# Packing the raw up weights by head, and double buffers in the expert stage

## The chip, the cores and the metric

The kernel runs on one core of a Trainium2 chip. Its engines are TensorE (PE, with its weight loads shown as PEld), VectorE (DVE), ScalarE (ACT), GpSimd (POOL) and SyncE (SP). SP issues the plain transfers, POOL the indirect ones (gathers and scatters by a list of row numbers). The metric is the device time of one execution in microseconds (us), lower being better; a figure without a unit in the text below is in us.

## The reference, cut to what matters

A cross attention layer and a mixture of experts follow each other, in float32, on 32 x 128 = 4096 tokens of 512 features.

```python
kv_c = kv @ W_kvc;  q_c = q @ W_dq                      # 128 and 192 wide
q_nope = heads(q_c @ W_uq); k_nope = heads(kv_c @ W_uk); v = heads(kv_c @ W_uv)   # 16 heads of 128
q_rope, k_rope = rope(q_c @ W_qr), rope(kv_c @ W_kr)
attn = softmax(masked((q_nope . k_nope + q_rope . k_rope) * scale))
x = x + heads_out(attn @ v) @ W_o
logits = layernorm(x) @ w_gate                          # 8 experts, the best 2 of each token
out_e = (silu(xs @ wi_0[e]) * (xs @ wi_1[e])) @ wo[e]   # on the tokens of expert e
x = x + sum over the 2 experts of weight * out_e
```

The kernel never forms keys and values by head. It folds the up weights once: for each head `A = W_uq W_uk^T` (a query is multiplied by it and meets the latent of the keys directly) and `Bo = W_uv W_o` (the latent result goes to the output directly).

## The kernel before

Float32 products are made of three passes in a rounded type: each operand is split into a high part (written by ACT) and a low part (the rest, written by DVE), and the helper `three` (lines 613 to 615) multiplies high by high, high by low and low by high. So nearly every result in a PSUM bank is first read by ACT, then by DVE, and the bank is free when DVE is done.

**Prologue.** SP loads the constants, the first tokens and all weights of the attention. PE turns and projects the first group, and folds the weights in between: `fold_up(h)` makes A of head h (two matmuls, lines 628 and 629; bank names `wa0` to `wa15`), `fold_out(h)` makes Bo (line 637; `wb0` to `wb15`). `absorbed(i)` multiplies the queries by A of the heads 2i and 2i+1 (`qa0` to `qa7`). Six banks are handed round in the order of the list PRO_NAMES; ACT and DVE empty them in the order of PRO_SPLITS. The raw weights `ukT`, `uqT`, `uvT` and `wo_r` lie in the place that the finished `Bo_hi` and `Bo_lo` take later. The order is written out by hand, the same on PE, ACT and DVE: all `fold_up`, then all `fold_out`, with the `qa` in between. On DVE, `constants()` and two `mask` calls (from line 1473) stand among them.

**Body.** 16 groups of two rows go through attention, in a loop of 15 and a last one. The diff doesn't touch it.

**Expert stage.** Tokens are sorted by expert into 72 tiles of 128 rows, handled as 36 pairs; s is 0 or 1 within a pair. Each pair takes these steps:

- POOL: `pick` copies the row numbers of a tile into `idg[s]` (line 1865), `fetch` gathers the rows into `xg[s]` (line 1870). `gather_next(i)` does so for pair i+2. `add(n)` copies the row numbers of a finished tile into `ids[s]` (line 1897) and scatters `ysb[s]` into the output, adding to it (line 1904).
- PE: `up` (24 matmuls), `turn_tokens` of the next pair (8 transposes, line 941), `down` of the pair before (12 matmuls), `turn_inner` (4 transposes, line 974).
- ACT: the activation, the high parts, and the high part of the tile's output weights.
- DVE: the gate product, low parts, `scaled(n)` (result times routing weight into `ysb[s]`, line 1738), the low part `wo_lo` of the output weights (line 1727). In the first pairs `split` also splits an expert's input weights `wi` (line 1497).

There is one `xg`, `ysb`, `idg` and `ids` for each s. So `scaled(n)` waits until the scatter before has landed, `fetch` waits until PE has turned the rows there, and the copy of row numbers in `add(n)` waits for the landing as well:

```python
dve.wait_ge(y_added[s], n * 16)               # in scaled(n), line 1737
pool.wait_ge(xt_full[s], i + 2)               # in gather_next(i), line 1888
pool.wait_ge(y_added[s], n * 16)              # in add(n), ahead of the copy
hold(pool, y_added[1 - s], other)             # in add(n), ahead of the scatter
```

The last of these keeps two scatters that may name the same row apart. Its value `other` comes from a table: a tile of the same expert as its neighbour may go at once, the first tile of an expert (and a filler tile at the end) waits until the scatter just before it, in the other slot, has landed. POOL works strictly in program order, so what waits there holds up all that stands behind it. PE, DVE and POOL each run a loop with one pair per iteration (PE: lines 991 and 993).

Of the kernel before, what the change touches and what calls it, by code (L numbers as in the profile page):

```python
# [29 lines left out]
P = 128  # L30
# [12 lines left out]
HQ = 4  # L43
# [9 lines left out]
PAIRS = TILES // 2  # L53
WI = 2 * DC * 2 * M
# [59 lines left out]
class Splits:  # L114
# [20 lines left out]
PRO_NAMES = """x0 x1 kv qc kvc wa0 wa1 qr00 qr01 wa2 wa3 krt wa4 qt00 qr10 wa5 qt01 qr11 wa6 qt10 wa7 wa8  # L135
    qt11 wa9 qa0 wa10 qa1 wa11 qa2 wa12 wa13 qa3 wa14 wa15 qa4 wb0 qa5 wb1 qa6 wb2 qa7 wb3 wb4 wb5 wb6 wb7
    wb8 wb9 wb10 wb11 wb12 wb13 wb14 wb15""".split()
PRO_SPLITS = """wkvc ctx wdq x0 x1 kv qc kvc wqr0 wqr1 wa0 wa1 wa2 wa3 krt wa4 qt00 wa5 qt01 wa6 qt10 wa7 wa8
    qt11 wa9 qa0 wa10 qa1 wa11 qa2 wa12 wa13 qa3 wa14 wa15 qa4 wb0 qa5 wb1 qa6 wb2 qa7 wb3 wb4 wb5 wb6 wb7
    wb8 wb9 wb10 wb11 wb12 wb13 wb14 wb15""".split()  # L140
# [23 lines left out]
def xattn_moe_program(nc, x, ctx, itok, W_kvc, W_dq, W_uq, W_qr, W_uk, W_kr, W_uv, W_o,  # L164
# [5 lines left out]
    with top:  # L170
# [163 lines left out]
        xg = [sb(f"xg{s}", [P, D], F32) for s in range(2)]  # L334
# [7 lines left out]
        ysb = [sb(f"ysb{s}", [P, D], F32) for s in range(2)]  # L342
        idg = [sb(f"idg{s}", [P, 1], I32) for s in range(2)]
        ids = [sb(f"ids{s}", [P, 1], I32) for s in range(2)]
# [15 lines left out]
        w_uv = [sem(f"w_uv{i}") for i in range(NQ)]  # L360
# [66 lines left out]
        N_SMALL, N_UP = 4, 2  # L427
# [54 lines left out]
        def _(sp):  # L482
# [13 lines left out]
            def load_up(i):  # L496

                n = slice(i * HQ, (i + 1) * HQ)
                sp.dma_start(ukT[:, n, :], W_uk.rearrange("(h p) n -> p h n", p=HD)[:, n, :]).then_inc(w_up[i], 16)
                sp.dma_start(uqT[:, n, :], W_uq.rearrange("(h p) n -> p h n", p=HD)[:, n, :]).then_inc(w_up[i], 16)  # L500

            def load_out(i):

                n = slice(i * HQ, (i + 1) * HQ)
                sp.dma_start(uvT[:, n, :], W_uv.rearrange("(h p) n -> p h n", p=HD)[:, n, :]).then_inc(w_uv[i], 16)
                sp.dma_start(wo_r[:, 4 * i:4 * i + 4, :],
                             W_o.rearrange("(h p) n -> p h n", p=HD)[:, 4 * i:4 * i + 4, :]).then_inc(w_o[i], 16)
# [102 lines left out]
        def _(pe):  # L610
# [12 lines left out]
            def fold_up(h):  # L623

                if h % HQ == 0:
                    pe.wait_ge(w_up[h // HQ], 16 * N_UP)
                o = wait_free(pe, U_PRO, f"wa{h}", 0)
                pe.matmul(o[:, 0:P], uqT[:, h, 0:P], ukT[:, h, :], start=True, stop=True)
                fill(U_PRO, f"wa{h}", pe.matmul(o[:, P:2 * P], uqT[:, h, P:2 * P], ukT[:, h, :], start=True, stop=True))

            def fold_out(h):

                if h % HQ == 0:
                    pe.wait_ge(w_uv[h // HQ], 16)
                    pe.wait_ge(w_o[h // HQ], 16)
# [51 lines left out]
            def absorbed(u, r, i):  # L687
# [9 lines left out]
                fill(u, f"qa{i}", ins)  # L697

# [214 lines left out]
            for i in range(3):  # L913
                fold_up(i + 9)
                absorbed(u, 0, i)
            for i in (3, 4):
                fold_up(2 * i + 6)
                fold_up(2 * i + 7)
                absorbed(u, 0, i)
            for i in (5, 6, 7):  # L920
                fold_out(i - 5)
                absorbed(u, 0, i)
            for h in range(3, H):
                fold_out(h)
# [11 lines left out]
            def turn_tokens(s, n):  # L936
# [3 lines left out]
                for c in range(DC):  # L940
                    ins = pe.transpose(X_BANK[s][:, c * P:(c + 1) * P], xg[s][:, c * P:(c + 1) * P], ident)
# [35 lines left out]
            def pair(i, wait_weights, first=False):  # L977
                up(i, wait_weights)
                for s in range(2):
                    turn_tokens(s, i + 2)  # L980
# [7 lines left out]
            turn_tokens(0, 1)  # L988
            turn_tokens(1, 1)
# [9 lines left out]
        def _(act):  # L999
# [154 lines left out]
            folded_up(0)  # L1154
            folded_up(1)
            folded_up(2)
            folded_up(3)
            act.wait_ge(kz_ready, 2)
            keys_turned(u, 0)
            folded_up(4)  # L1160
            rotary(u, 0, 0, 0)
            folded_up(5)
            rotary(u, 0, 0, 1)
            folded_up(6)
            rotary(u, 0, 1, 0)
            folded_up(7)
            folded_up(8)
            rotary(u, 0, 1, 1)
            for i in range(3):
                folded_up(i + 9)  # L1170
                absorbed(u, 0, i)
            for i in (3, 4):
                folded_up(2 * i + 6)
                folded_up(2 * i + 7)
                absorbed(u, 0, i)
            for i in (5, 6, 7):
                folded_out(i - 5)
                absorbed(u, 0, i)
            for h in range(3, H):
                folded_out(h)  # L1180
# [53 lines left out]
        def _(dve):  # L1234
# [375 lines left out]
            folded_up(4)  # L1610
            rotary_low(hs, u, 0, 0, 0)
            rotary(u, 0, 0, 1, 0)
            folded_up(5)
            rotary_low(hs, u, 0, 0, 1)
            rotary(u, 0, 0, 1, 1)
            folded_up(6)
            rotary_low(hs, u, 0, 1, 0)
            folded_up(7)
            folded_up(8)
            rotary_low(hs, u, 0, 1, 1)  # L1620
            for i in range(3):
                folded_up(i + 9)
                absorbed(hs, u, 0, i)
            for i in (3, 4):
                folded_up(2 * i + 6)
                folded_up(2 * i + 7)
# [4 lines left out]
            for i in (5, 6, 7):  # L1631
                folded_out(i - 5)
                absorbed(hs, u, 0, i)
            for h in range(3, H):
                folded_out(h)
# [94 lines left out]
            def scaled(n):  # L1730
# [3 lines left out]
                for s in range(2):  # L1734
                    dve.wait_ge(y_full[s], n)

                    dve.wait_ge(y_added[s], n * 16)
                    dve.tensor_scalar(ysb[s][:, :], Y_BANK[s][:, :], listed[:, bass.ds(cols[s], 1), 1].bitcast(F32),  # L1738
                                      None, ALU.mult).then_inc(y_done[s], 1)

            def pair(i, first=False):
# [6 lines left out]
                if not first:  # L1748
                    scaled(i)
# [5 lines left out]
            split(EARLY)  # L1755
            pair(0, first=True)
            with dve.Fori(1, E - EARLY) as i:
                split(i + EARLY)
                pair(i)
            with dve.Fori(E - EARLY, PAIRS) as i:  # L1760
                pair(i)
            scaled(PAIRS)


        @block.gpsimd
        def _(pool):
# [94 lines left out]
            def pick(t, s, before):  # L1861

                wait(pool, x_got[s], before)
                col = pool.value_load(col_of[0:1, bass.ds(t, 1)], min_val=0, max_val=PADCOL)  # L1864
                pool.tensor_copy(idg[s][:, :], listed[:, bass.ds(col, 1), 0]).then_inc(idg_ready, 1)  # L1865

            def fetch(s, order):

                hold(pool, idg_ready, order)
                pool.indirect_dma_start(xg[s][:, :], None, xn2_rows,  # L1870
                                        bass.IndirectOffsetOnAxis(ap=idg[s][:, 0:1], axis=0)).then_inc(x_got[s], 16)

            def gather(t, s, before, order):
                pick(t, s, before)
                fetch(s, order)

            for s in range(2):
                gather(s, s, 0, s + 1)
            for s in range(2):
                pool.wait_ge(xt_full[s], 1)  # L1880
                gather(2 + s, s, 16, s + 3)

            def gather_next(i):
                for s in range(2):
                    pick(i * 2 + (4 + s), s, i * 16 + 32)
                for s in range(2):

                    pool.wait_ge(xt_full[s], i + 2)  # L1888
                    fetch(s, i * 2 + (s + 5))

            def add(n):

                for s in range(2):
# [3 lines left out]
                    pool.tensor_copy(ids[s][:, :], listed[:, bass.ds(col, 1), 0]).then_inc(ids_ready[s], 1)  # L1897
                for s in range(2):
# [3 lines left out]

                    hold(pool, y_added[1 - s], other)
                    pool.indirect_dma_start(out, bass.IndirectOffsetOnAxis(ap=ids[s][:, 0:1], axis=0), ysb[s][:, :],  # L1904
                                            None, compute_op=ALU.add).then_inc(y_added[s], 16)

            gather_next(0)
            with pool.Fori(1, PAIRS) as i:  # L1908
                gather_next(i)
                add(i)  # L1910
            add(PAIRS)
# [10 lines left out]
def laid_out(name, a):  # L1922
# [5 lines left out]
    if name in ("L0_xattn_W_uk", "L0_xattn_W_uv"):  # L1928
        return a.T

    if name == "L0_xattn_W_uq":
        return np.concatenate([a, a[P:QC]], 0).T
# [24 lines left out]
```

## Time and profile before

| | us |
|---|---|
| median of 3 runs (1678.9 to 1681.71) | 1681.38 |
| profiled execution, its own time | 1690.58 |
| its span | 1688.8 |
| PE busy in the span | 1569.4 (93%) |
| DVE busy | 1169.5 (69%) |
| ACT busy | 752.9 (45%) |
| POOL busy | 488.8 (29%) |

The span is cut in three by what is going on: the prologue to about 70, the body to about 1277, and the expert stage to the end. Busy times are those of the whole; matmuls overlap, so a PE that is busy all the time need not be at its peak. Names of lines are those of the code printed above.

### The profile page before, as it was taken

What the parts mean: (1) busy time and instruction counts of PE and PEld (TensorE: products, weight loads), DVE (VectorE), ACT (ScalarE), POOL (GpSimd) and SP (SyncE); (2) the same over time, 40 slices, a digit from 0 to 9 for tenths busy, and PEclk for the clock granted to TensorE, in tenths of its full rate; (3) what the DMA queues carried; (4) which work ended last, traced back from release to release, by engine and by line L of the source; (5) the groups of instructions that cost most, each with busy time, mean ns of one, the idle gap of its engine ahead of it and who ended that gap; (6) DMA issues with size and microseconds to landing.
All of it is one profiled execution on the core that took longest, in us unless ns stands there. A gap on an engine that the chain in (4) does not pass through costs nothing. (4 is left out here: it accounts for less than half of the span.)

```text
span 1688.8 us, 32505 instructions
## 1 busy us (share of the span) xinstructions
PE 1569.4 (93%) x9720; PEld 1369.7 (81%) x9721; DVE 1169.5 (69%) x2464; ACT 752.9 (45%) x2017; POOL 488.8 (29%) x655
## 2 busy tenths in 40 slices
PE   5999999999999999999999999999966999999993
PEld 4789898888989898898989888898945777778772
DVE  5767777776867777776767777686765655566652
ACT  3545353534435353544535353543524544444441
POOL 2112111221212112221211122121113555566653
PEclk9999999999999999999999999999987999999996
DMA  9010111001011100001011101100308555565654
GB/s 314 7 44 27 44 36 37 30 32 37 25 43 44 37 25 37 31 31 43 25 44 37 37 28 35 37 25 31 94 25 270 108 98 98 93 111 101 105 99 68
DMA packets 67237, 105.32 MB, mean 62 GB/s; under 512 B 8208, under 2 KB 32016, under 8 KB 67216
## 3 DMA queue, kind: packets, MB, share of 16 engines
q0 software_dynamic: 18928, 39.66, 13.1%
q1 hardware_dynamic: 48288, 65.40, 11.5%
q8 instruction: 10, 0.16, 0.0%
q14 instruction: 11, 0.09, 0.0%
HBM read 68.53 MB, written 36.50 MB: 62 GB/s over the span
## 5 line engine op out<-in xcount | busy, mean ns | idle before, releaser
L1019 ACT ACTIVATE probs<-probs,negmax 128x128 f32<-128x128 f32 x512 | 198.8, 391 | 95.2 <-DVE negmax L1282 95.2
L1003 ACT ACTIVATE tT_hi<-bank 128x512 fp32r<-128x512 f32 x256 | 150.7, 595 | 200.9 <-PE bank L758 159.0
L1809 POOL TENSOR_TENSOR rotc<-rotc,rots 128x256 f32<-128x256 f32 x64 | 47.4, 740 | 591.1 <-DVE rots L1326 591.1
L613 PE MATMUL bank<-Bo_hi,tT_hi 128*128 128x512 f32 x512 | 204.4, 399 | 0.2 <-DVE tT_lo L1239 0.2
L1239 DVE TENSOR_TENSOR tT_lo<-bank,tT_hi 128x512 fp32r<-128x512 f32 x256 | 174.6, 687 | 42.6 <-ACT tT_hi L1003 40.9
L615 PE MATMUL bank<-Bo_hi,tT_lo 128*128 128x512 f32 x512 | 202.0, 395 | 0.0
L614 PE MATMUL bank<-Bo_lo,tT_hi 128*128 128x512 f32 x512 | 201.8, 394 | 0.0
L1003 ACT ACTIVATE q_abs<-bank 128x512 fp32r<-128x512 f32 x160 | 95.7, 598 | 171.5 <-PE bank L695 119.5
L1904 POOL DMA_INDIRECT rows_out<-ysb,ids x72 | 130.5, 1812 | 84.7 <-issue 56.6
L1738 DVE TENSOR_SCALAR ysb<-bank,listed 128x512 f32<-128x512 f32 x72 | 54.0, 751 | 142.7 <-DMA rows_out<-ysb,ids 141.7
L614 PE MATMUL bank<-kvT_lo,q_abs 128*128 128x128 f32 x512 | 141.1, 276 | 0.0
L615 PE MATMUL bank<-kvT_hi,q_abs 128*128 128x128 f32 x512 | 140.4, 274 | 0.0
L1239 DVE TENSOR_TENSOR q_abs<-bank,q_abs 128x512 fp32r<-128x512 f32 x160 | 109.0, 691 | 44.1 <-ACT q_abs L1003 42.3
L1279 DVE TENSOR_TENSOR probs<-bank,outside 128x512 f32<-128x512 f32 x128 | 87.9, 687 | 65.3 <-PE bank L615 65.3
L1821 POOL DMA_INDIRECT lists<-entry,slot x64 | 64.1, 1001 | 219.8 <-DVE tokid L1468 190.9
L613 PE MATMUL bank<-kvT_hi,q_abs 128*128 128x128 f32 x512 | 127.3, 249 | 0.0
L613 PE MATMUL bank<-wi,xgT_hi 128*128 x288 | 117.1, 406 | 8.1 <-issue 6.0
L615 PEld LDWEIGHTS bank<-Bo_hi,tT_lo 128*128 128x128 f32 x512 | 96.1, 188 | 22.6
L614 PEld LDWEIGHTS bank<-Bo_lo,tT_hi 128*128 128x128 f32 x512 | 96.3, 188 | 21.9
L613 PEld LDWEIGHTS bank<-Bo_hi,tT_hi 128*128 128x128 f32 x512 | 96.4, 188 | 21.6 <-DVE tT_lo L1239 0.6
L615 PE MATMUL bank<-wi,xgT_lo 128*128 x288 | 113.3, 394 | 0.0
L614 PE MATMUL bank<-wi,xgT_hi 128*128 x288 | 113.2, 393 | 0.0
(243 smaller groups left out, 4480.2 us busy)
## 6 DMA issues: line engine op xcount, KB each, us to landing
xin<-x SPq DMA_DIRECT2D x16, 512.0 KB, 4.3
x<-x SPq DMA_DIRECT2D x32, 256.0 KB, 2.7
rows_out<-x SPq DMA_DIRECT2D x32, 256.0 KB, 2.0
xn_rows<-xn SPq DMA_DIRECT2D x32, 256.0 KB, 2.0
wi<-L_ffn_wi SPq DMA_DIRECT2D x16, 512.0 KB, 4.6
xn<-ctx SPq DMA_DIRECT2D x15, 512.0 KB, 3.5
wo_r<-L_xattn_W_o SPq DMA_DIRECT2D x4, 1024.0 KB, 10.3
wos<-L_ffn_wo SPq DMA_DIRECT2D x8, 512.0 KB, 4.7
```

Source lines behind the costliest of these rows:

```text
L613: pe.matmul(o, l_hi, r_hi, start=start, stop=False, skip_group_check=True)
L614: pe.matmul(o, l_hi, r_lo, start=False, stop=False, skip_group_check=True)
L615: return pe.matmul(o, l_lo, r_hi, start=False, stop=stop, skip_group_check=True)
L1003: act.activation(dst, o[:, n0:n1], ACT.Copy).then_inc(hi_done, 1)
L1019: ins = act.activation(probs[:, h, :], probs[:, h, :], ACT.Exp, bias=negmax[:, h:h + 1], accum_out=rowsum[:, h:h + 1])
L1239: ins = dve.tensor_tensor(dst, o[p0:p1, n0:n1], hi_part.bitcast(F32), ALU.subtract)
L1279: dve.tensor_tensor(probs[:, hs, :], S_BANK[c][:, :].rearrange("p (h k) -> p h k", h=HQ), outside[s][:, :].unsqueeze(1).to_broadcast([P, H ...
L1738: dve.tensor_scalar(ysb[s][:, :], Y_BANK[s][:, :], listed[:, bass.ds(cols[s], 1), 1].bitcast(F32), None, ALU.mult).then_inc(y_done[s], 1)
L1809: pool.tensor_tensor(c_[:, :, 0:h], c_[:, :, 0:h], s_[:, :, h:R], ALU.subtract).then_inc(rot_done, 1)
L1821: pool.indirect_dma_start(lists, bass.IndirectOffsetOnAxis(ap=slot[:, j:j + 1], axis=0), entry[:, j, :], None).then_inc(list_st, 16)
L1904: pool.indirect_dma_start(out, bass.IndirectOffsetOnAxis(ap=ids[s][:, 0:1], axis=0), ysb[s][:, :], None, compute_op=ALU.add).then_inc(y_ad ...
```

## The change

The three up weights come as one array `W_up`, in which each head has its 128 columns of W_uk, 256 of W_uq and 128 of W_uv side by side. A head's raw weights are then just as long as its `Bo_hi`, and lie where that will be written. So `fold_out` of a head no longer has to come after every head's `fold_up`; SP's loads and all three engines' orders now go by quarters of four heads. `absorbed_first` adds a wait until DVE has written both heads' parts. In the expert stage `xg`, `ysb`, `idg` and `ids` have a second buffer each (index k, the pair's parity), the waits are moved accordingly, and the loops of PE, DVE and POOL are rewritten: the first pairs written out (six on PE and DVE, two on POOL), then two pairs per iteration.

```diff
-        ukT = sb("ukT", [P, H, KVC], F32)
-        uqT = sb("uqT", [P, H, 2 * P], F32)
-        uvT = sb("uvT", [P, H, KVC], F32)
+        up_r = sb("up_r", [P, H, 4 * P], F32)
+        ukT, uqT, uvT = up_r[:, :, 0:P], up_r[:, :, P:3 * P], up_r[:, :, 3 * P:4 * P]
...
             def load_up(i):
                 n = slice(i * HQ, (i + 1) * HQ)
-                sp.dma_start(ukT[:, n, :], ...).then_inc(w_up[i], 16)
-                sp.dma_start(uqT[:, n, :], ...).then_inc(w_up[i], 16)
+                sp.dma_start(up_r[:, n, :], W_up.rearrange("(h p) n -> p h n", p=HD)[:, n, :]).then_inc(w_up[i], 16)
             def load_out(i):
-                sp.dma_start(uvT[:, n, :], ...).then_inc(w_uv[i], 16)
                 sp.dma_start(wo_r[:, 4 * i:4 * i + 4, :], ...).then_inc(w_o[i], 16)
...
             load_up(0)
             load_rope()
+            load_out(0)
             for i in range(1, NQ):
                 load_up(i)
-            for i in range(NQ):
                 load_out(i)
...
+            def absorbed_first(i):
+                for h in (2 * i, 2 * i + 1):
+                    wait_drained(pe, U_PRO, f"wa{h}", 0)
+                absorbed(U_PRO, 0, i)
...  PE's order, ACT's and DVE's likewise:
-            fold_up(4)
+            fold_out(0)
             rotary_turn(u, 0, 0, 0, 0)
             rotary(u, 0, 1, 0)
-            fold_up(5)
+            fold_out(1)
             rotary_turn(u, 0, 0, 0, 1)
             rotary(u, 0, 1, 1)
-            fold_up(6)
+            fold_out(2)
             rotary_turn(u, 0, 0, 1, 0)
-            fold_up(7)
-            fold_up(8)
+            fold_out(3)
+            fold_up(4)
             rotary_turn(u, 0, 0, 1, 1)
...
+            for h in (8, 9, 10, 11):
+                fold_up(h)
+            for i in (2, 3, 4, 5):
+                fold_out(i + 6)
+                absorbed_first(i)
+            for h in (12, 13, 14, 15):
+                fold_up(h)
+            for i in (6, 7):
+                fold_out(i + 6)
+                absorbed_first(i)
+            fold_out(14)
+            fold_out(15)
...  DVE, between qa5 and wa12:
             constants()
             mask(0, 0)
             mask(0, 1)
...  expert stage, PE:
-            pair(0, True, first=True)
-            with pe.Fori(1, E - EARLY + 1) as i:
-                pair(i, True)
-            with pe.Fori(E - EARLY + 1, PAIRS) as i:
-                pair(i, False)
+            for i in range(E - EARLY + 1):
+                pair(i, i % 2, True, first=(i == 0))
+            with pe.Fori((E - EARLY + 1) // 2, PAIRS // 2) as m:
+                for k in range(2):
+                    pair(m * 2 + k, k, False)
...  DVE, scaled(n, k):
-                    dve.wait_ge(y_added[s], n * 16)
-                    dve.tensor_scalar(ysb[s][:, :], ...)
+                    wait(dve, y_added[s], n * 16 - 16)
+                    dve.tensor_scalar(ysb[s][k][:, :], ...)
...  POOL:
-            def pick(t, s, before):
-                wait(pool, x_got[s], before)
+            def pick(t, s, k, turned):
+                wait(pool, xt_full[s], turned)
...
-            def fetch(s, order):
+            def fetch(s, k, got, order):
+                wait(pool, x_got[s], got)
                 hold(pool, idg_ready, order)
...
-            def gather_next(i):
+            def gather_next(i, k):
                 for s in range(2):
-                    pick(i * 2 + (4 + s), s, i * 16 + 32)
-                for s in range(2):
-                    pool.wait_ge(xt_full[s], i + 2)
-                    fetch(s, i * 2 + (s + 5))
+                    pick(i * 2 + (4 + s), s, k, i + 1)
+                for s in range(2):
+                    fetch(s, k, i * 16 + 32, i * 2 + 6)
-            def add(n):
+            def add(n, k):
                 for s in range(2):
-                    pool.wait_ge(y_added[s], n * 16)
+                    wait(pool, y_added[s], n * 16 - 16)
                     col = pool.value_load(...)
                     pool.tensor_copy(ids[s][k][:, :], ...)
                 for s in range(2):
                     other = pool.value_load(...)
                     pool.wait_ge(ids_ready[s], n)
                     pool.wait_ge(y_done[s], n)
+                    pool.wait_ge(y_added[s], n * 16)
                     hold(pool, y_added[1 - s], other)
                     pool.indirect_dma_start(out, ..., compute_op=ALU.add).then_inc(y_added[s], 16)
```

## Rows read from the trace of the kernel before

**Rows 1.** Windows: stretch in us, length, busy of each engine, PE clock, DMA share, GB/s
```profile
0.00:70.00 70.00, 47.56 (x265) 37.71 (x266) 46.72 (x102) 32.02 (x75) 15.53 (x32) 0.95 0.59 193
...
1484.00:1613.00 129.00, 127.00 (x627) 104.26 (x626) 81.88 (x130) 58.31 (x104) 80.47 (x104) 1.00 0.61 107
```

**Rows 2.** Waits in the expert stage, 1277 to 1689: us in total, times, longest
```profile
DVE ysb L1738 <- DMA rows_out<-ysb,ids: 141.7, 69, 5.2
...
PE bank L941 <- DMA xg<-xn_rows,idg: 31.5, 13, 19.4
...
POOL rows_out L1904 <- DMA rows_out<-ysb,ids: 28.1, 7, 4.2
```

**Rows 3.** Timeline of POOL, 1502 to 1517: start, length, instruction, idle before and releaser
```profile
1502.19 1.57 POOL L1904 DMA_INDIRECT rows_out<-ysb,ids  x1 [0.31 <-issue]
...
1508.45 0.18 POOL L1897 COPY ids<-listed 128x1 int32 x1 [1.13 <-DMA rows_out<-ysb,ids]
1509.94 1.99 POOL L1904 DMA_INDIRECT rows_out<-ysb,ids  x1 [1.31 <-issue]
1512.24 1.59 POOL L1904 DMA_INDIRECT rows_out<-ysb,ids  x1 [0.30 <-issue]
```

**Rows 4.** Timeline of POOL, 1337 to 1355, around a held scatter
```profile
1344.48 1.59 POOL L1904 DMA_INDIRECT rows_out<-ysb,ids  x1 [4.19 <-DMA rows_out<-ysb,ids]
...
1353.71 1.58 POOL L1904 DMA_INDIRECT rows_out<-ysb,ids  x1 [0.30 <-issue]
```

**Rows 5.** Line 974 on PE, all 36 pairs (durations in ns, first and last start)
```profile
L974 PE MATMUL bank<-cst,inter x144: 270/272/329, 1291.0 to 1656.3; 128*128 128x128 f32 x144
```

**Rows 6.** Timeline of PE: line 974 of the first two pairs, and of a slow one
```profile
1290.96 0.66 PE L974 MATMUL bank<-cst,inter 128*128 128x128 f32 x4
...
1302.64 0.60 PE L974 MATMUL bank<-cst,inter 128*128 128x128 f32 x4
...
1613.19 0.60 PE L974 MATMUL bank<-cst,inter 128*128 128x128 f32 x4
...
1627.11 0.60 PE L974 MATMUL bank<-cst,inter 128*128 128x128 f32 x4
```

**Rows 7.** PE's sequencer at the top of its loop, line 993 (ns)
```profile
L993 PEldq COMPARE_BRANCH  x30: 76/208/208, 1353.9 to 1654.0; - x30
```

**Rows 8.** DMA issues: tile, queue, count, median us to landing
```profile
xg<-xn_rows,idg POOLq DMA_INDIRECT x76, 3.8
```

**Rows 9.** Timeline of DVE at the end, from 1653
```profile
1656.85 0.75 DVE L1738 TENSOR_SCALAR ysb<-bank,listed 128x512 f32<-128x512 f32 x1 [1.81 <-DMA rows_out<-ysb,ids]
```

**Rows 10.** Timeline of POOL at the end, the last four scatters
```profile
1661.52 1.98 POOL L1904 DMA_INDIRECT rows_out<-ysb,ids  x1 [1.32 <-issue]
1667.59 1.57 POOL L1904 DMA_INDIRECT rows_out<-ysb,ids  x1 [4.09 <-DMA rows_out<-ysb,ids]
...
1674.95 1.57 POOL L1904 DMA_INDIRECT rows_out<-ysb,ids  x1 [1.20 <-issue]
1680.26 1.56 POOL L1904 DMA_INDIRECT rows_out<-ysb,ids  x1 [3.74 <-DMA rows_out<-ysb,ids]
```

**Rows 11.** Waits of PE in the prologue, 14 to 70
```profile
PE bank L613 <- DVE wqr_st L1485: 3.6, 1, 3.6
PE bank L683 <- POOL rotc L1810: 2.6, 2, 1.7
```

**Rows 12.** Timeline of DVE in the prologue: the constants, and what follows them
```profile
52.09 0.21 DVE L1473 CAST tri<-tri_r 128x128 bf16<-128x128 f32 x1
...
54.09 0.68 DVE L1239 TENSOR_TENSOR Bo_lo<-bank,Bo_hi 128x512 fp32r<-128x512 f32 x1
```

**Rows 13.** Timeline of POOL, 1318 to 1331
```profile
1319.11 2.98 POOL L1904 DMA_INDIRECT rows_out<-ysb,ids  x1 [0.30 <-issue]
```

**Rows 14.** Timeline of DVE at the same time
```profile
1318.36 2.29 DVE L1497 TENSOR_TENSOR wi<-wi  x1
```

**Rows 15.** DMA queues of the whole span: packets, MB, share of 16 engines
```profile
q8 instruction: 10, 0.16, 0.0%
```

More of the change, by code:

```diff
@@ L133 @@
 OWN_KINDS = ("pt", "pv", "xt", "lg", "rk")
[L135 to L140, printed above, removed]
+PRO_NAMES = """x0 x1 kv qc kvc wa0 wa1 qr00 qr01 wa2 wa3 krt wb0 qt00 qr10 wb1 qt01 qr11 wb2 qt10 wb3 wa4
+    qt11 wa5 wa6 wa7 wb4 qa0 wb5 qa1 wb6 wb7 wa8 wa9 wa10 wa11 wb8 qa2 wb9 qa3 wb10 qa4 wb11 qa5 wa12 wa13
+    wa14 wa15 wb12 qa6 wb13 qa7 wb14 wb15""".split()
+PRO_SPLITS = """wkvc ctx wdq x0 x1 kv qc kvc wqr0 wqr1 wa0 wa1 wa2 wa3 krt wb0 qt00 wb1 qt01 wb2 qt10 wb3 wa4
+    qt11 wa5 wa6 wa7 wb4 qa0 wb5 qa1 wb6 wb7 wa8 wa9 wa10 wa11 wb8 qa2 wb9 qa3 wb10 qa4 wb11 qa5 wa12 wa13
+    wa14 wa15 wb12 qa6 wb13 qa7 wb14 wb15""".split()
 LAST_NAMES = [n for n in BODY_NAMES if n[:2] in OWN_KINDS]
@@ L341, in xattn_moe_program @@
         wo_lo = [sb(f"wo_lo{s}", [P, WO], F32R) for s in range(2)]
-        ysb = [sb(f"ysb{s}", [P, D], F32) for s in range(2)]
-        idg = [sb(f"idg{s}", [P, 1], I32) for s in range(2)]
-        ids = [sb(f"ids{s}", [P, 1], I32) for s in range(2)]
+        ysb = [[sb(f"ysb{s}{k}", [P, D], F32) for k in range(2)] for s in range(2)]
+        idg = [[sb(f"idg{s}{k}", [P, 1], I32) for k in range(2)] for s in range(2)]
+        ids = [[sb(f"ids{s}{k}", [P, 1], I32) for k in range(2)] for s in range(2)]
         filled = {k: sem(f"filled{k}") for k in range(8)}
@@ L1630, in _ @@
             mask(0, 1)
-            for i in (5, 6, 7):
-                folded_out(i - 5)
+            for h in (12, 13, 14, 15):
+                folded_up(h)
+            for i in (6, 7):
+                folded_out(i + 6)
                 absorbed(hs, u, 0, i)
-            for h in range(3, H):
-                folded_out(h)
+            folded_out(14)
+            folded_out(15)
             dve.wait_ge(spare_st, 16)
@@ L1753, in pair @@
                     wo_of_tile(s, i)
[L1755 to L1762, printed above, removed]
+            for i in range(E - EARLY + 1):
+                if i < E - EARLY:
+                    split(i + EARLY)
+                pair(i, i % 2, first=(i == 0))
+            with dve.Fori((E - EARLY + 1) // 2, PAIRS // 2) as m:
+                for k in range(2):
+                    pair(m * 2 + k, k)
+            scaled(PAIRS, 1)
         @block.gpsimd
@@ L1901, in add @@
                     pool.wait_ge(y_done[s], n)
+                    pool.wait_ge(y_added[s], n * 16)
                     hold(pool, y_added[1 - s], other)
[L1904 to L1911, printed above, removed]
+                    pool.indirect_dma_start(out, bass.IndirectOffsetOnAxis(ap=ids[s][k][:, 0:1], axis=0),
+                                            ysb[s][k][:, :], None, compute_op=ALU.add).then_inc(y_added[s], 16)
+            gather_next(0, 0)
+            gather_next(1, 1)
+            add(1, 0)
+            with pool.Fori(1, PAIRS // 2) as m:
+                for k in range(2):
+                    gather_next(m * 2 + k, k)
+                    add(m * 2 + k, 1 - k)
+            add(PAIRS, 1)
             for s in range(2):
@@ L1947 @@
         a = np.asarray(inputs[name])
+        if name == "L0_xattn_W_uq":
+            uq = np.concatenate([a, a[P:QC]], 0)
+            parts = [np.asarray(inputs["L0_xattn_W_uk"]), uq, np.asarray(inputs["L0_xattn_W_uv"])]
+            name, a = "W_up", np.concatenate([w.T for w in parts], 1)
+        elif name in ("L0_xattn_W_uk", "L0_xattn_W_uv"):
+            continue
         arrays[name] = np.ascontiguousarray(laid_out(name, a))
```

153 lines of the change are left out of this document (74 added, 79 removed).

## Prediction

> **What bounds the kernel now.** I read the page's slices first, then the busy times by stage, the waits of each stage, and last the timelines of POOL, DVE and PE around a few pairs. In the prologue PE is busy for 47.6 of 70, and DVE for nearly as long [rows 1]; PE is filled from about 30 on, and what it waited for before was DVE's split of the rotary weights and POOL's rotary sums, never a load [rows 11]. The body isn't touched. So the question is the expert stage.
>
> There the longest wait is DVE's, for scatters to land before it may write `ysb` again: 141.7 in all [rows 2]. That alone is no cost, since DVE isn't the bound. PE is: in the calm stretch it is busy 127 of 129, and that stretch holds 13 pairs, 9.92 each [rows 1]. But all 36 pairs take 1656.3 - 1291.0 = 365.3 for 35 intervals [rows 5], 10.4 each. The slow ones cost the rest: one took 1627.11 - 1613.19 = 13.9 [rows 6]. In these PE waits for its gathered rows (31.5 in all, of which 19.4 is the start of the stage), and each follows a held scatter on POOL; there are 7 of those, for 28.1 [rows 2].
>
> POOL's cycle explains both. In the calm stretch the second scatter of a pair goes out at 1502.19; its landing lets POOL copy the next row numbers at 1508.45; 1.5 later the first scatter goes out, 2.3 after that the second, at 1512.24 [rows 3]. That ring lasts 10.05, a little more than PE's pair, so the gathers have no margin. A hold adds 4.19 - 0.30 = 3.9 to it [rows 4], the gathers behind it come late, and PE stands.
>
> **The change, part by part: the second buffers.** With two `ids` and two `ysb` the copy of row numbers and `scaled` wait for the scatter before the last. The ring is gone, and POOL's pair is what POOL itself does. [Rows 4] show that: between 1344.48 and 1353.71 POOL waits for nobody, 9.23. The change adds two waits a pair, which no row prices; the 0.30 between two scatters holds waits and a register load, so I bound them by 0 and 0.3 and take 0.07: 9.3. POOL is now faster than PE.
>
> With two `xg` a gather is issued for the pair after next. Its lead grows by one PE pair, 9.8, and a gather takes 3.8 to land [rows 8]; so POOL may run some 6.0 late before PE notices.
>
> PE keeps its 9.92, but its loop closes once for two pairs: the branch is 0.21 on its sequencer [rows 7], half of which is 0.1 a pair if nothing hides it. I take 9.8. Bounds: 9.92 if it is hidden, 9.6 if all that idles in the calm stretch, 2.0 over 13 pairs, goes too.
>
> The holds stay: two tiles of different experts can still name the same row. Seven, of which two are among the last scatters [rows 10]; five are left for the course. An expert has 8192 / 8 / 128 = 8 tiles on average, 4 pairs. In 4 pairs with one hold POOL needs 4 x 9.3 + 3.9 = 41.1, PE 4 x 9.8 = 39.2, so POOL falls 1.9 further behind with each. Four in a row would leave it 3.9 + 3 x 1.9 = 9.6 behind, 3.6 beyond the 6.0 that is forgiven. Between 0 and 3.6 I take 2. As a cross-check, POOL alone would need 35 x 9.3 + 5 x 3.9 = 345.
>
> Sum: the first interval stays as it is, 1302.64 - 1290.96 = 11.7 [rows 6], since it has no scatter in it; 34 x 9.8 = 333.2; 2 for lateness: 346.9, against 365.3: 18.4 less.
>
> **The end.** The last scatters run one after the other, as filler tiles are held. The first of the last four waits for DVE, which would be ready to scale at 1656.85 - 1.81 = 1655.0 but for a landing [rows 9]; with the second buffer the scatter could go at 1655.0 + 0.75 + 0.1 = 1655.9 instead of 1661.52 [rows 10], 5.6 earlier. Between the second and third lie 7.36, in which a landing, the copy and a register load follow each other; the change has copied before, so it shrinks to about the 5.31 that separate the third and fourth: 2.0 less. If POOL is still 1 late from the last hold: 5.6 + 2.0 - 1 = 6.6. Bounds: 2.0 if it is 6 late, 7.6 if it isn't.
>
> **The prologue.** The work is the same. The dearer `fold_out` now stands in the two gaps in which PE waited for the rotary sums, 2.6 [rows 11]; that is the most to be gained. Against it: `absorbed_first(6)` waits for DVE's parts of heads 12 and 13, which stand behind `constants()` and the masks, 54.09 - 52.09 = 2.0 [rows 12]. Before, PE had other folds to run meanwhile; now the four folds ahead are short. Behind that wait stand `qa6`, `wb13`, `qa7` and the last two folds, and then the body. I take 0 between -2.6 and +2.0. The wait of 3.6 stays, as its releaser stays. The loads cost nothing: about 5.4 MB (by the shapes) come before the first output quarter is complete, which even at the mean rate of [rows 1], with its idle time, 193 GB/s, is 28, and its fold stands after the rotary products. If they came later than needed, PE would lose as much.
>
> All together: 18.4 + 6.6 + 0 = 25.0. The profiled execution has 1690.58 around a span of 1688.8, 9.2 over the median of the runs; I take the difference to the median: 1681.4 - 25 = 1656.4.
>
> **A port that POOL shares with DVE.** While DVE subtracts two operands in SBUF (1318.36, for 2.29), a scatter that is otherwise issued in 1.59 takes 2.98 [rows 13, 14, 3]; it ends 1.44 after DVE's instruction does, as if it had begun only then. The first scatter's 1.99 against the second's 1.59 [rows 3] looks like a smaller case: 0.4 a pair is already in the 9.23. Once POOL no longer waits for landings, its transfers meet DVE's `wo_lo` elsewhere, and both could pay. The Trainium skill, "SBUF — State Buffer", section "Who interferes with whom", says that a VectorE instruction with two SBUF inputs contends with a GpSimd instruction that reads SBUF, and that the one that issues later is fully blocked; by that rule, the trace agrees, as far as one instruction goes. It speaks against counting on 9.3, and gives the first rival.
>
> **The rivals.** (a) POOL becomes the bound. If each pair pays 0.4 more, as the first scatter does now, its cycle is 9.7: 35 x 9.7 + 5 x 3.9 = 359, 6.3 less than before, and at the end only the 2.0: 1673. For it: the rows just named. Against: one DVE instruction is met either way, and half the loop branches go.
>
> (b) The buffers don't help: POOL's own cycle, with new waits and port, comes to the 10.05 of the ring it replaces. It would take 0.75 more than I count; then only the end gains, 2.0: 1679, no change. Against it stands [rows 4].
>
> (c) Slower: PE's, DVE's and POOL's loops are twice as long, and the first pairs are written out. If such a loop had to be fetched again in each of its 15 iterations, it would cost a transfer's landing, about as long as a gather's 3.8, 57 in all, 32 more than the gain: 1713. It decides from 25 / 15 = 1.7 an iteration. Against it: ten packets of code of 16 KB in the whole span [rows 15], though the body's loop, with hundreds of matmuls, also ran 15 times.
>
> **How the numbers follow.** My forecast, PE the bound again, gets 0.70, with a range of its own from 1646 to 1666; (a) 0.17, around 1673; (b) 0.05; (c) 0.04; 0.04 is left for more gain than I count. The low end: PE at 9.6 (33 pairs and more, 6.8), no lateness (2), 1 more at the end, and 2.6 in the prologue, 12.4 less: 1644. The high end takes in most of (a): 1672. A measurement of this kernel can tell about 0.2% from no change, 3.4. Faster by more than that: the forecast, (a) and the rest, 0.91; within: (b), 0.05; slower: (c), 0.04.
>
> **What would show it.** In the changed kernel's profile: DVE's wait for landings before `ysb` nearly gone; `ids` no longer waiting for a landing; the first and last start of line 974 about 347 apart, with no interval above 12 beyond the first, and few waits for `xg`; seven holds of about 4 as before; the last four scatters closer to the last transposes by 6 or 7; the body beginning within 2.6 of where it does. The prediction is wrong if POOL's cycle without a wait is 9.7 or more, if transposes still wait for gathers after each hold (then 6.0 of lead isn't there), or if packets of code recur through the stage.

## The result, and the profile after

The changed kernel takes 1671.79 us (median of 10 executions, 1664.38 to 1681.49) against 1681.92 for the kernel before (10 executions): a ratio of 0.9933, interval 0.9915 to 0.9952. It is faster by 10.1 us; I had forecast 25. The time lies at the upper end of my range, and 15.4 over the number.

Its profiled execution is the shortest of the ten: 1664.38 around a span of 1662.6. Against the profiled execution of before that is 26.2 less, so profile against profile shows what I worked out, and the medians don't. The stages, read from the first and last starts in either trace:

| us | before | after | forecast |
|---|---|---|---|
| start of the groups (body) | 69.93 | 70.17 | -2.6 to +2.0 |
| groups, to the first token transpose | 1207.7 | 1206.7 | 0 |
| from there to the first inner transpose | 13.4 | 13.2 | none |
| 35 intervals of the inner transposes | 365.0 | 346.2 | -18.4 |
| last of them to the end | 32.9 | 26.4 | -6.6 |

The inner transposes (line 983 now), all 36 pairs, for [rows 5], and the code queue for [rows 15]:

```profile
L983 PE MATMUL bank<-cst,inter x144: 270/272/329, 1290.0 to 1636.6; 128*128 128x128 f32 x144
```
```profile
q8 instruction: 13, 0.21, 0.0%
```

Waits of the expert stage, 1277 to the end, DVE's, PE's and POOL's (us in total, times, longest), for [rows 2]:

```profile
DVE ysb L1762 <- DMA rows_out<-ysb,ids: 11.8, 11, 1.4
...
PE bank L950 <- DMA xg<-xn_rows,idg: 26.9, 6, 19.3
...
POOL rows_out L1925 <- DMA rows_out<-ysb,ids: 20.6, 6, 4.2
```

The ring is gone: DVE's 141.7 are 11.8. But of PE's 26.9 of waits for tokens 20.4 are the stage's start (19.3 and 1.1), and the other 6.5 lie in two places where I had wanted none. All intervals are 9.53 to 9.58 but the first (11.03) and these two: 16.40 and 12.89. Here is the larger one, first on POOL, then on PE, then the windows around it (engines' busy time, granted clock, DMA share, GB/s), for [rows 4] and [rows 6]; the last window is the calm stretch of [rows 1], in which PE no longer idles:

```profile
1335.05 1.63 POOL L1925 DMA_INDIRECT rows_out<-ysb,ids  x1 [0.16 <-issue]
1340.90 1.59 POOL L1925 DMA_INDIRECT rows_out<-ysb,ids  x1 [4.22 <-DMA rows_out<-ysb,ids]
...
1345.06 1.02 POOL L1896 DMA_INDIRECT xg<-xn_rows,idg  x1 [0.84 <-POOL idg L1890]
...
1353.33 1.02 POOL L1896 DMA_INDIRECT xg<-xn_rows,idg  x1 [0.84 <-POOL idg L1890]
```
```profile
1339.33 0.60 PE L983 MATMUL bank<-cst,inter 128*128 128x128 f32 x4
...
1348.35 0.66 PE L950 MATMUL bank<-cst,xg 128*128 128x128 f32 x4 [2.94 <-DMA xg<-xn_rows,idg]
1349.69 1.12 PE L950 MATMUL bank<-cst,xg 128*128 128x128 f32 x4 [0.69 <-DMA xg<-xn_rows,idg]
...
1355.73 0.50 PE L983 MATMUL bank<-cst,inter 128*128 128x128 f32 x3
```
```profile
1346.00:1350.00 4.00, 0.96 (x6) 0.73 (x7) 0.55 (x2) 0.60 (x1) 2.78 (x5) 0.86 0.44 131
1350.00:1354.00 4.00, 4.00 (x12) 3.26 (x11) 1.49 (x3) 0.60 (x1) 2.85 (x5) 0.50 0.82 100
...
1484.00:1613.00 129.00, 129.00 (x646) 107.42 (x645) 88.55 (x137) 61.48 (x108) 83.97 (x108) 1.00 0.59 109
```

The reader should see three things. The held scatter stands ahead of the gathers in POOL's queue, so the gather goes out at 1345.06 and its tokens come 3.29 later, 2.94 after PE was ready. The wait costs more than itself: behind it the granted clock is 0.50, the 1.2 GHz level, and the interval grows by 16.40 - 9.57 = 6.8, of which 3.6 is waiting. And POOL, when late, needs only 1353.33 - 1345.06 = 8.27 for a pair; its own pace isn't the trouble.

The prologue: PE's waits for DVE there (line, releaser, us in total, times, longest), for [rows 11, 12]. The rotary waits fell from 2.6 to 0.9, and `absorbed_first(6)` waits 2.0 for the parts that stand behind the constants.

```profile
PE bank L609 <- DVE A_st L1254: 2.0, 1, 2.0
PE bank L609 <- DVE Bo_lo L1254: 1.9, 1, 1.9
PE bank L678 <- POOL rotc L1834: 0.9, 2, 0.5
```

And the end, the last four scatters, for [rows 10]:

```profile
1637.74 1.62 POOL L1925 DMA_INDIRECT rows_out<-ysb,ids  x1 [0.91 <-DVE ysb L1762]
1643.01 1.57 POOL L1925 DMA_INDIRECT rows_out<-ysb,ids  x1 [3.64 <-DMA rows_out<-ysb,ids]
...
1648.51 1.57 POOL L1925 DMA_INDIRECT rows_out<-ysb,ids  x1 [3.62 <-DMA rows_out<-ysb,ids]
1654.01 1.56 POOL L1925 DMA_INDIRECT rows_out<-ysb,ids  x1 [3.94 <-DMA rows_out<-ysb,ids]
```

Open at this point: why executions of the changed kernel are mostly longer than the profiled one, and whether that of before was longer than most.

### The profile page after: what moved, and what is told of

Read it like the earlier page. It is cut to its first block, busy times and chain, and to the rows that moved or that the text cites. A ratio compares the mean times of both kernels' runs of the same rounds, so it can differ in the third digit from the quotient of the medians.

```text
span 1662.6 us, 32316 instructions
## 1 busy us (share of the span) xinstructions
PE 1560.3 (94%) x9720; PEld 1367.0 (82%) x9721; DVE 1174.8 (71%) x2464; ACT 754.7 (45%) x2017; POOL 501.1 (30%) x655
## 3 DMA queue, kind: packets, MB, share of 16 engines
q1 hardware_dynamic: 44064, 65.40, 11.3%
## 4 chain that ended last, share of the span: by engine, by line
PE 83%; issue 4%; DVE 4%; DMA 3%; ACT 3%; POOL 1%; POOLq 1%; DVEq 0%; SPq 0%; ACTq 0%
PE bank L609 23%; PE bank L611 22%; PE bank L610 22%; PE bank L759 3%; DMA rows_out<-ysb,ids 2%; PE bank L797 2%; PE bank L950 2%; PE bank L690 1%; PE bank L689 1%; PE bank L640 1%; PE bank L669 1%; PE bank L668 1%; PE bank L678 1%; PE bank L788 1%; PE bank L632 1%
## 5 line engine op out<-in xcount | busy, mean ns | idle before, releaser
L1925 POOL DMA_INDIRECT rows_out<-ysb,ids x72 | 126.5, 1756 | 86.0 <-DVE ysb L1762 33.5
L611 PE MATMUL bank<-kvT_hi,q_abs 128*128 128x128 f32 x512 | 140.4, 274 | 0.0
L1750 DVE TENSOR_TENSOR wo_lo<-wos,wo_hi 128x1024 fp32r<-128x1024 f32 x72 | 85.1, 1222 | 19.1 <-ACT wo_hi L1221 18.9
```

Of the source, the lines that this page charges most:

```text
L611: return pe.matmul(o, l_lo, r_hi, start=False, stop=stop, skip_group_check=True)
L1750: dve.tensor_tensor(wo_lo[s][:, :], wos[:, bass.ds(ex * WO, WO)], wo_hi[s][:, :].bitcast(F32), ALU.subtract).then_inc(wo_split[s], 1)
```

## The experiments

Ratios are against the kernel before, timed on the same chip in the same session (median there 1689.3 to 1691.5), with the 95% interval.

**Both kernels again, and each half of the change alone.** The halves are cut along the diff: the prologue's loads, folds and orders, and the expert stage's buffers and loops.

> The kernel before, unchanged, for a second profile and for the spread. Where do the 9 us lie by which its first profiled execution (1690.58) stood above the median of its timed runs (1681.9)? Theory A (the first profile was taken in a slow execution whose expert stage had more stalls than usual): a new profile near 1682 has the 36 line-974 transposes over about 356 us in the place of 365.3, so that the change can save only about 10 there. Theory B (the 9 us lie in the groups or the prologue, through the granted clock): the line-974 series is again 364 to 366 and the stretch from the first weight load to the first line-941 transpose is shorter than the 1277.6 us of the first profile by what the total is shorter.

> The changed kernel, unchanged, for a second profile: its first one was the fastest of ten timed executions (1664.4 against a median of 1671.8). Theory A (holds that follow each other make GpSimd late, PE waits for gathered tokens, and this happens more often in most executions than in the first profile): at a total near 1672 the 36 line-983 transposes take about 353 us in the place of 346.2, with four or five intervals above 12 us in the place of two. Theory B (the variation lies ahead of the expert stage): the series is again 346 to 347 and the first line-950 transpose is some 7 us later than 1276.8.

> Only the expert stage's half of the change: the double buffers and the loops of two pairs, with the kernel before's own folded weights and order of folds. If the whole gain comes from the expert stage and the prologue is neutral, 1671 to 1673, a ratio of 0.994 with the kernel before. Rival (the packed loads and the new order of folds cost time in the timed executions which the one profile does not show): 1657 to 1663, a ratio of 0.987.

> Only the prologue's half: the packed weights, loads and folds by quarter of the heads, with the kernel before's single buffers in the expert stage. My prediction had this at 0 (between a gain of 2.6 us and a loss of 2.0): 1679 to 1684, a ratio of 0.999 to 1.001. Rival (the packed prologue costs what is missing): 1690 to 1697, a ratio of 1.006 or more.

Before again: 1689.73, ratio 0.9997; line 974 takes 364.5. On this chip nothing sets the first profile of before apart, and theory A finds no support; for the first timing's median of 1682 it stays open. After again: 1677.71, 0.9915 (0.9893 to 0.9937). Experts only: 0.9907 (0.9894 to 0.9920). Prologue only: 1.0013 (1.0004 to 1.0022). The gain is the expert half's, and the prologue costs a little; the two add up to the change. In the profiles they do so by different accounts, though: experts only has the clock at 1.00 and three stalls (intervals of 14.94, 11.48 and 15.29), one more than after.

The new profile of after (1676.92) shows where. Its series is 348.8 with two stalls, against 346.2; but the groups start at 70.73 and the first token transpose comes at 1284.79, 1214.1 in the place of 1206.7. That is theory B. PE's windows (busy, granted clock, DMA share, GB/s):

```profile
60.00:68.00 8.00, 5.98 (x34) 1.00 0.00 0
68.00:72.50 4.50, 2.61 (x18) 1.00 0.00 0
72.50:85.50 13.00, 13.00 (x64) 0.50 0.01 2
85.50:90.00 4.50, 4.50 (x36) 0.92 0.00 0
```

After its two waits (2.02 and 1.89, the missing busy time of the first two rows) PE ran 13 us at the 1.2 GHz level: 64 matmul records where the profile of before has 109, some 6.5 us lost. Of the six timed executions two took 1669.4 and 1669.5 at a mean clock of 0.979, the others 1676.9 to 1680.2 at 0.973 to 0.975.

**Which wait lets the clock fall.** First the new one was taken away:

```diff
+            constants()
             folded_out(5)
...
-            constants()
-            mask(0, 0)
-            mask(0, 1)
             for h in (12, 13, 14, 15):
...
             folded_out(15)
+            mask(0, 0)
+            mask(0, 1)
```

> The changed kernel with VectorE's constants moved ahead to before the low part of the sixth output fold, and its two masks moved behind the last one, so that the 2.0 us which it spent on them is no longer between the low parts of the folds of heads 11 and 12. Theory C (in most executions of the changed kernel, as in its second profile, the granted clock falls to 0.50 for some 13 us at the start of the groups, at a cost of 6.7 us; what brings it on is the new 2.02 us wait of TensorE for A_st, 7 us ahead of the 1.89 us one that was there before): the 2.02 us wait is gone, the clock stays at 1.00 from 70 to 90 us, and the median comes down to where the changed kernel's undisturbed executions lie, a ratio of 0.986 to 0.989 with the kernel before, with no second group of times. Theory D (the clock falls by the 1.89 us wait ahead of the groups, which stays): the fall and the ratio of the changed kernel stay, 0.9915 to 0.9935.

0.9925 (0.9909 to 0.9941). Theory C fell, and D, that the last wait brings the fall, stood: the 2.02 wait is gone, the groups start at 68.15, and the clock falls all the same, for longer; the groups take 1217.4. The same windows:

```profile
60.00:68.00 8.00, 6.24 (x30) 1.00 0.00 0
68.00:72.50 4.50, 4.35 (x23) 0.58 0.00 0
72.50:85.50 13.00, 13.00 (x63) 0.50 0.01 2
85.50:90.00 4.50, 4.50 (x24) 0.59 0.00 0
```

Then the last wait was filled with work, in that kernel, in the changed kernel as it is, and in the kernel before:

```diff
             fold_out(15)
+            for _ in range(16):
+                pe.matmul(ps[0][:, 0:GT], A0_hi[:, 0, :], q_hi[:, 0, :], start=True, stop=True)
             pe.wait_ge(consts_ready, 3)
```

> The kernel with constants and masks moved (of the run before), and 16 matmuls of 128x256 into a bank that nothing reads, put where TensorE waits 1.89 us for the last Bo_lo ahead of the groups. Theory E (TensorE's idle time at the end of the prologue brings the fall of the granted clock on): no wait over 0.5 us from 45 to 75 us, the clock at 1.00 from 60 to 100 us, the stretch from the first body matmul to the first line-950 transpose about 1207 us in the place of 1217, and a ratio of 0.986 to 0.988. Rival F (the fall belongs to the start of the groups, and what stands ahead of it does not matter): the clock at 0.50 for 13 to 20 us again, a ratio of 0.991 to 0.994.

> The changed kernel, constants and masks where it has them, with the 16 matmuls of 128x256 where TensorE waits 1.89 us ahead of the groups; the 2.02 us wait for A_st stays. If the last wait is what lets the clock fall in most executions: 0.986 to 0.989 (about 2 us above the 0.9862 of the kernel without either wait at most), one group of times. If the 2.02 us wait does it as well: 0.990 to 0.993, with the clock at 0.50 for some 13 us after 65 us in part of the executions.

> The kernel before with 16 matmuls of 128x256 put where TensorE waits 1.89 us for the last Bo_lo ahead of the groups, the edit that brought the changed kernel from 0.9925 to 0.9862. If the kernel before nearly never has the clock fall there (three profiles of three show 1.00): a ratio of 0.999 to 1.001. If it has it in a large part of its executions: 0.994 to 0.998.

Neither wait: 0.9862 (0.9848 to 0.9876), groups 1207.5. The 2.02 wait alone: 0.9875 (0.9855 to 0.9895), the clock at 1.00 though PE idled 2.0 in the first row. The kernel before, filled: 1.0008 (0.9997 to 1.0019). The rows of the run with the 2.02 wait alone:

```profile
60.00:68.00 8.00, 5.99 (x35) 1.00 0.00 0
68.00:72.50 4.50, 4.50 (x40) 1.00 0.00 0
72.50:85.50 13.00, 13.00 (x105) 1.00 0.01 2
```

So theory E holds, and the wait that matters most is the last one, which the change did not bring: it is 1.89 in both kernels. The ratios were taken on different chips; with the masks moved the intervals of 0.9925 and 0.9862 lie clear of each other, in the changed kernel those of 0.9915 and 0.9875 just touch. The profiles agree: of six with the new order and this wait as it is (the changed kernel's two, the prologue alone, the masks moved, and the two of the next part) three show the fall, of three with it filled none, and of ten with the old order none. By their times and mean clocks, four of the six executions above had it. Why it falls in some and not in others, and never in the old order, the runs don't settle. The new order by itself isn't enough: in the prologue-only kernel the clock stayed at 1.00 in the profile, and 1.0013 leaves no room for a fall in most of its executions. In the old order the 11.3 us ahead of that wait are matmuls of 512 columns without a break, in the new one they alternate with shorter ones; I did not try that apart.

**What the held scatters cost.** One edit on GpSimd, and one that needs no holds:

```diff
+                    if s and between:
+                        between()
                     other = pool.value_load(...)
...
-            add(1, 0)
             with pool.Fori(1, PAIRS // 2) as m:
                 for k in range(2):
-                    gather_next(m * 2 + k, k)
-                    add(m * 2 + k, 1 - k)
+                    add(m * 2 + (k - 1), k, lambda: gather_next(m * 2 + k, k))
+            add(PAIRS - 1, 0)
             add(PAIRS, 1)
```
```diff
-                    hold(pool, y_added[1 - s], other)
-                    pool.indirect_dma_start(out, ...
+                    hold(pool, y_added[1 - s], 16)
+                    pool.indirect_dma_start((out, out1)[s], ...
```

> The changed kernel with one edit on GpSimd: the next pair's two gathers are issued between the two scatters of a pair in the place of behind both, so that a scatter that is held for the other slot's landing has the gathers to fill its 3.9 us. Theory T1 (what the expert stage fell short by are the two or three stalls in which TensorE waits for gathered tokens behind a held scatter, 10 to 13 us with the fall of the clock that follows them): the series of 36 line-983-like transposes takes 336 to 339 us in the place of 346 to 351, no interval above 12 but the first, and the ratio falls by 0.006 against the changed kernel's, to 0.985 to 0.987. Rival (the stalls come from the gather's own transfer or from the splits at the stage's start, not from the holds): the series stays at 346 to 351, and the ratio at 0.9915 to 0.9935.

> The changed kernel with the second slot's scatters sent to a tensor of their own, so that no scatter needs to be held for the other slot; the second slot's sums are left out of the result. It prices all holds. T1: series 336 to 338, and the tail from the last line-983 transpose to the end 7 to 8 us shorter than 26.4 (the holds of 3.64, 3.62 and 3.94 in it go, less what waits for the last landing instead), a ratio of 0.981 to 0.983. Rival (holds are forgiven by the lead, as I had assumed for most of them): series 346 to 351, tail shorter, a ratio of 0.987 to 0.989.

Gathers in between: 0.9840 (0.9822 to 0.9858), series 336.4, no interval over 9.58 but the first. No holds: 0.9772 (0.9750 to 0.9794), series 336.5, and 19.0 from the last inner transpose to the end, although the clock fell at the start of the groups in its profile (1213.4 for them). This run leaves the second slot's sums out of the result. T1 holds: the stalls are the held scatters', about 10 us, and go when the gathers don't queue behind them. The same pair as above, in the run with the gathers between: the two scatters lie as far apart (5.89, and 5.85 above), but the gathers go out between them, from 1340.41, and fill the time of the landing; what the second scatter waits for last is DVE's result, for 0.83. The waits for tokens that PE has left, 20.9, are all at the stage's start.

```profile
1337.67 1.60 POOL L1927 DMA_INDIRECT rows_out<-ysb,ids  x1 [0.16 <-issue]
...
1340.41 1.03 POOL L1896 DMA_INDIRECT xg<-xn_rows,idg  x1 [0.84 <-POOL idg L1890]
1341.74 0.98 POOL L1896 DMA_INDIRECT xg<-xn_rows,idg  x1 [0.30 <-issue]
1343.56 1.60 POOL L1927 DMA_INDIRECT rows_out<-ysb,ids  x1 [0.83 <-DVE ysb L1762]
```
```profile
PE bank L950 <- DMA xg<-xn_rows,idg: 20.9, 2, 19.3
```

Not all of it arrives: the end takes 30.3 in the place of 26.4. A pair's second scatter, now behind the gathers, goes out 6.9 after the first there (1628.27 after 1621.33; 1.9 in the changed kernel), and the four scatters after it are held for 3.3 to 4.6 each.

**Which buffers.** Each part of the expert half alone, on the kernel before with its prologue: the loops of two pairs with all buffers single, with `xg` and `idg` doubled, and with `ysb` and `ids` doubled.

> The kernel before with one part of the change alone: loops of two pairs (and the first pairs written out), with its single buffers and its own prologue. Theory U1 (the branch at the end of a one-pair loop is hidden while GpSimd sets the pace, so it is worth something only with the double buffers): 1688 to 1692 on these chips, a ratio of 0.998 to 1.001. Theory U2 (a loop's branch costs TensorE 0.3 us in each of 36 pairs, and that is what brought the interval to 9.57 in the place of my 9.8): a ratio of 0.993 to 0.996.

> The kernel before with the loops of two pairs and the double buffers for gathered tokens and their indices alone (rows to be scattered and their indices single, prologue as before). My prediction gave the two kinds of buffer one sum. Theory X1 (the gain is the early gather's: TensorE's waits for tokens, 31.5 us in all before, go): a ratio of 0.990 to 0.993, near the 0.9907 of the whole expert half. Theory X2 (with ysb and ids single VectorE still waits for the scatters' landing, 141.7 us of it before, and that delays GpSimd's gathers): 0.995 to 0.999.

> The kernel before with the loops of two pairs and the double buffers for rows to be scattered and their indices alone (gathered tokens single, prologue as before). The double buffers for tokens alone gave 1.0006. Theory Y1 (the scatter's landing, for which VectorE waited 141.7 us before, sets the pace, and with it out of the way a single token buffer does nearly as well): a ratio of 0.991 to 0.994. Theory Y2 (it takes both: with single token buffers a gather can only be issued once the tokens before it are turned, and its landing becomes the next wait): 0.997 to 1.001, with TensorE's waits for gathered tokens above the 12 to 31 us of before.

Loops: 1.0009 (0.9998 to 1.0019), as U1 had it. Tokens: 1.0006 (0.9998 to 1.0015); X1 fell, and X2 was still too kind. Rows: 0.9877 (0.9859 to 0.9895), beyond what Y1 said, and no worse than the whole expert half's 0.9907. The double buffers for tokens carry nothing; with them DVE still waits 140.4 for landings, and with the rows' alone 13.1:

```profile
DVE ysb L1741 <- DMA rows_out<-ysb,ids: 140.4, 68, 5.1
```
```profile
DVE ysb L1741 <- DMA rows_out<-ysb,ids: 13.1, 11, 1.6
```

Rows alone have two stalls as well, of 14.65 and 14.64, and a series of 348.0; with tokens doubled too there were three, in a series of 350.7. A second token buffer doesn't bring a gather forward that stands behind a held scatter in POOL's program.

**All that helped, and the prologue's worth.**

> The gathers between the two scatters, with the constants and masks moved and the wait ahead of the groups filled: all that has helped, or may. If theory E holds, the gain of the gathers in between (0.984) and some 2 us from the wait that is gone add up without a fall of the clock, 0.981 to 0.984. If rival F holds, the prologue's edits bring the fall back in most executions, 0.986 to 0.990.

> The kernel before's prologue with the whole expert half and the gathers issued between the two scatters. Set against the run with the packed prologue, its masks moved and its wait filled (0.981), it prices the packed prologue once the clock no longer falls: worth 2 us, this comes to 0.982 to 0.9835; worth nothing, 0.980 to 0.982.

Gathers between, constants and masks moved, last wait filled: 1659.26 against 1691.02, 0.9810 (0.9797 to 0.9823), faster than both kernels. With the old prologue and the gathers between: 0.9837 (0.9820 to 0.9855). The packed prologue with its waits mended would thus be worth some 0.0027 x 1690 = 4.5 us; but the intervals overlap, the chips differ, and the two profiles lie 1.3 apart, so its size isn't shown.

**The kernel before, three times more.**

> The kernel before once more, one profile. If this chip has it near 1682 in the timed runs, the profile tells in which stage the 8 us lie by which the first profile (1690.6) stood above: theory B1, the expert stage (series of line 974 of 356 to 358); theory B2, the groups (first line-941 transpose at 1270). If this chip has it near 1690, nothing is told apart.

The three later profiles had it at 1691.29, 1686.73 and 1687.28, on chips with 1689 to 1692 in the timed runs; two of them were repeats of this one with the same theories. Line 974 took 365.0, 362.8 and 363.1, the groups 1207.9, 1207.9 and 1208.0. What differs is the expert stage, by 2; a chip with a median near 1682 was not met again, so the 8 us between the first timing's median and the first profile stay open.

## Why the forecast missed

For the rows' buffers the mechanism was right, and the sum was near, in part by luck, as two errors in it cancel: with the fall of the clock away the change gives (1 - 0.9875) x 1691.5 = 21 us, where I had 25. As it is, it gives (1 - 0.9915) x 1690 = 14 on another chip. The profiles of before and after on that one differ by 13.4: series -15.8, end -4.7, the stretch between -0.3, the start of the groups +0.9, the groups +6.4.

- **The step that failed: "I take 0 between -2.6 and +2.0" for the prologue.** The 2.0 wait came where I had put it, and the rotary waits went as I had put it. What the step left out is what PE's idle time just ahead of the groups does to the clock: some 6 to 10 us in the profiles where it fell (1213.4, 1214.1 and 1217.4 for the groups, against 1206.7 to 1208.0), far above the term's upper end of 2.0. The prediction doesn't name the 1.89 wait: in the trace of before it costs itself alone, and I had taken it that it would go on doing so. [Rows 1] had the sign of it in their 0.95 for the prologue's clock, from a fall beside the 3.6 wait of [rows 11], and I did not ask after it. The Trainium skill, "TensorE: Matmul & The Clock Gate", section "What's actually happening", says that the gate opens and closes by how busy the engine has lately been, and that its phase isn't tied to the kernel's start; by that, a wait has a chance of a fall rather than a price, and the traces agree: behind the same 1.89 wait the granted clock is 1.00 in the changed kernel's first profile and 0.50 in its second.
- **"2 for lateness" was 10.2.** The two long intervals, less 9.57 each, are 6.8 and 3.3. The 6.0 of lead is there: in the calm stretch the gather goes out 9.1 ahead of its transpose and needs 3.3, which leaves 5.8. But at the first hold it stood at 5.3, 2.0 to spare, as the first pairs' scatters met DVE's splits (3.35 for one beside 1.59) and POOL had not yet caught up; and I priced the wait without the clock that falls behind it.
- **PE's 9.8 is 9.57**, below my lower bound of 9.6. The 9.92 was not PE's own pace, though PE was shown busy for 127 of 129: what idled there is 0.15 a pair, and before had single intervals of 9.57 in its one-pair loop, as in these lines. With the rows' buffers alone the undisturbed intervals are 9.53 to 9.59, with the loops alone the gain is nothing (1.0009); so the ring had stretched them, and the branch that I priced at 0.1 had not. That gave 34 x 0.23 = 8 us more. It paid for the lateness, so that the series came to 346.2 against 346.9 by two errors that cancel.

```profile
1636.68 0.60 PE L974 MATMUL bank<-cst,inter 128*128 128x128 f32 x4
...
1646.25 0.60 PE L974 MATMUL bank<-cst,inter 128*128 128x128 f32 x4
```

- **POOL's 9.3**, where it waits for nobody, is 8.27. Rival (a), POOL's pace, and rival (c), code (13 packets of 16 KB), did not come. The port showed where a scatter meets a subtraction of DVE's (3.35 beside the split of `wi`, up to 2.59 beside `wo_lo`, 1.58 alone), but POOL had time for that in the calm stretch, where it waits some 2.0 for DVE's result in each pair.
- **The end** came to -6.5 in one profile and -4.7 in the other, for -6.6.
- **I gave the buffers one sum**; the rows' carry it, the tokens' nothing (1.0006 alone). The lead that I put down to a second `xg` bought nothing that a run shows.
- **"I take the difference to the median"**: on the four chips of the later runs the 1690 of that profile is the usual time of the kernel before, and a median of 1682, as in the first timing, was met on none of them. Whether the change gains 10 there for the same reasons was not shown.

## What to carry to other kernels

A wait that costs only itself in one trace may cost several times as much once the work ahead of it is reordered (1.89 here, and 6 to 10 more by the clock): where TensorE idles just before a long dense stretch, look at the granted clock of several executions, and fill the wait. When a queue carries both transfers that may be held and transfers that another engine needs, put the needed ones ahead of the held ones before adding buffers. And undo a change by its parts: here one of two double buffers carried the gain, and the other none.

## What was not expected of the hardware

After a wait of 1.89 us ahead of the groups the granted clock was 0.50 for 13 to 20 us, though PE had been busy without a break for 5 us before it in one profile and some 25 in another; a wait of 2.02 some 7 us earlier did not in the run with the last wait filled, though it did, for some 3 us, in the profile of the run without holds. The same wait of 1.89, on the same releaser, left the clock at 1.00 in all five profiles of the kernel before.
